# Experts of a decoder layer in tiles of 256 rows, gate and up made transposed, first weights loaded per tile

## What was changed

The experts' rows come in tiles of 256 (`ET`), filled up to a multiple of 256; of 72 places in the tables 71 tiles are run. Gate and up are made turned: a 128 x 128 block of the first weights is the stationary operand and the tile's 256 turned rows are the moving one, so that the hidden values come out as the second product needs them, and the turn of the hidden rows and its copy go. Gate and up are made in two halves of 256 hidden units, with the second product of the tile before and the turn of the next tile's rows between them. A tile's first weights (1 MB) are loaded for it from DRAM into a ring of four, on the queue that loads its rows; the loads during the scan go. The results of a tile are added in two indirect DMAs of 128 rows, each still waiting for the one before.

```diff
@@ -35,13 +35,14 @@
 RG = 128
 LKV, CD = 120, 128
 NE, MD = 8, 512
-SLOTT = 2 * B * T // P + NE
+ET = 2 * P
+CAP = B * T + ET
+SLOTT = 2 * B * T // ET + NE
 TB = 8
 EPS = 1e-5
 EXP_HALF = 0.6065306597126334
 CUMS = 21
 RW = C + 2
-CAP = B * T + P
 GT = 2 * TT
...
@@ -55,7 +56,7 @@
         coef_d = dram("coef_d", (B, Q, T, NC6 * G))
         bg_d = dram("bg_d", (B * T, 2 * C))
         o_d = dram("o_d", (B, Q, T, G))
-        xs_d = dram("xs_d", (NE * CAP + P, RW))
+        xs_d = dram("xs_d", (NE * CAP + ET, RW))
         x2_d = dram("x2_d", (B * T + P, C))
 
         def sb(name, shape, dt=F32):
...
@@ -64,9 +65,7 @@
 
         ident = sb("ident", [P, P])
         nident = sb("nident", [P, P])
-        w13 = sb("w13", [P, NE * CC * 2 * MD])
         s_const = nc.alloc_semaphore("s_const")
-        s_w13 = nc.alloc_semaphore("s_w13")
         s_params = nc.alloc_semaphore("s_params")
         zero = sb("zero", [P, RW])
         ids = sb("ids", [P, NT + 1], I32)
...
@@ -796,12 +794,8 @@
                         sp.dma_start(kv[here, s * TB * NKV:(s + 1) * TB * NKV].rearrange("p (t n) g -> p t (n g)", t=TB),
                                      kv_v[there, bass.ds(row, TB)]).then_inc(ld[s], 16)
 
-                def others(i):
-                    sp.dma_start(w13[:, bass.ds(i * (2 * MD), 2 * MD)], w13_v[bass.ds(i * P, P)]).then_inc(s_w13, 16)
-
                 for s in range(2):
                     load(s * TB, s)
-                others(0)
                 for dst, src in loads:
                     sp.dma_start(dst, src, allow_slow_non_contiguous=True).then_inc(s_params, 16)
                 with sp.Fori(1, NBK // 2) as i:
...
@@ -810,7 +804,6 @@
                         done = sp.snap(row - TB)
                         sp.wait_ge(prod_ok[1], done)
                         load(row, s)
-                    others(i)
 
             @block.gpsimd
             def _(pool):
...
@@ -1143,12 +1136,14 @@
                     if isinstance(j, int) and 2 <= j < 6:
                         others(j - 2)
                     if isinstance(j, int) and j == 5:
-                        sp.dma_start(xs_d[NE * CAP:], zero[:]).then_inc(padded_ok, 16)
+                        sp.dma_start(xs_d[NE * CAP:].rearrange("(t p) f -> p t f", p=P),
+                                     zero[:].unsqueeze(1).broadcast_to([P, 2, RW])).then_inc(padded_ok, 16)
                 rounds(sp, load)
                 sp.wait_ge(end_ok, 1)
                 for e in range(NE):
-                    row = sp.value_load(end_row[0:1, e:e + 1], min_val=0, max_val=NE * CAP - P)
-                    sp.dma_start(xs_d[bass.ds(row, P)], zero[:]).then_inc(padded_ok, 16)
+                    row = sp.value_load(end_row[0:1, e:e + 1], min_val=0, max_val=NE * CAP - ET)
+                    sp.dma_start(xs_d[bass.ds(row, ET)].rearrange("(t p) f -> p t f", p=P),
+                                 zero[:].unsqueeze(1).broadcast_to([P, 2, RW])).then_inc(padded_ok, 16)
                 sp.wait_ge(padded_ok, 16 * (NE + 1))
 
             @block.tensor
...
@@ -1570,9 +1565,9 @@
                 wait(dve, "pt", B * (TT * SG))
                 then(dve.tensor_copy(j_row[:], j_int[:]))
                 then(dve.tensor_tensor(cnt[:], rank[0:1, GT], first_row[0:1], ALU.subtract))
-                then(dve.tensor_scalar(cnt[:], cnt[:], float(P - 1), None, ALU.add))
+                then(dve.tensor_scalar(cnt[:], cnt[:], float(ET - 1), None, ALU.add))
                 then(dve.tensor_copy(cnt_i[:], cnt[:]))
-                then(dve.tensor_scalar(cnt_i[:], cnt_i[:], -P, None, ALU.bitwise_and))
+                then(dve.tensor_scalar(cnt_i[:], cnt_i[:], -ET, None, ALU.bitwise_and))
                 then(dve.tensor_copy(padded[:], cnt_i[:]))
                 last_tile, k, n = padded, 0, 1
                 while n < NE:
...
@@ -1589,6 +1584,7 @@
                 then(dve.tensor_scalar(row_f[:], row_f[:], float(NE * CAP), None, ALU.min))
                 then(dve.tensor_copy(tile_rows[:], row_f[:]))
                 then(dve.tensor_scalar(te[:], te[:], float(NE - 1), None, ALU.min))
+                then(dve.tensor_copy(tile_experts[:], te[:]))
                 pair = te[:].rearrange("p (n k) -> p n k", k=2)
                 dve.tensor_copy(te_before[:, 0:1], te[:, 0:1])
                 dve.tensor_copy(te_before[:, 1:], pair[:, 0:SLOTT // 2 - 1, 1])
...
@@ -1600,7 +1596,7 @@
             @block.gpsimd
             def _(pool):
                 pool.iota(e_int[:], pattern=[[1, NE]], base=0, channel_multiplier=0).then_inc(m_const, 1)
-                pool.iota(j_int[:], pattern=[[P, SLOTT]], base=0, channel_multiplier=0).then_inc(m_const, 1)
+                pool.iota(j_int[:], pattern=[[ET, SLOTT]], base=0, channel_multiplier=0).then_inc(m_const, 1)
                 pool.memset(ones[:], 1.0)
                 pool.memset(before[:], 1.0).then_inc(S["own"], 1)
                 pool.wait_ge(S["own"], 1)
...
@@ -1680,22 +1676,25 @@
             return nc.alloc_semaphore(name)
 
         MC = MD // P
-        x = sb("e_x", [P, 2, C])
-        x_t = sb("e_x_t", [P, 2, CC, P])
-        h = sb("e_h", [P, 2, MD])
-        h_t = sb("e_h_t", [P, 2, MC, P])
-        y = sb("e_y", [P, 2, C])
+        ER = ET // P
+        LAST = SLOTT - 2
+        x = sb("e_x", [P, 2, ER, C])
+        x_t = sb("e_x_t", [P, 2, CC, ET])
+        h = sb("e_h", [P, 2, 2 * ET])
+        h_t = sb("e_h_t", [P, 2, MC, ET])
+        y = sb("e_y", [P, 2, ER, C])
         MR = 4
-        to = sb("e_to", [P, MR, 2], U32)
-        xt_p = ps("e_xt_p", [P, 512])
-        ht_p = ps("e_ht_p", [P, MC, P])
-        gate_p = [ps(f"e_gate_p{i}", [P, MD]) for i in range(2)]
-        up_p = [ps(f"e_up_p{i}", [P, MD]) for i in range(2)]
-        y_p = [ps(f"e_y_p{i}", [P, 512]) for i in range(2)]
+        w13 = sb("e_w13", [P, MR, CC, 2 * MD])
+        to = sb("e_to", [P, MR, ER, 2], U32)
+        xt_p = ps("e_xt_p", [P, CC, ET])
+        gate_p = [ps(f"e_gate_p{i}", [P, 2, ET]) for i in range(2)]
+        up_p = [ps(f"e_up_p{i}", [P, 2, ET]) for i in range(2)]
+        y_p = [ps(f"e_y_p{i}", [P, ER, C]) for i in range(2)]
         ld = [sem(f"e_ld{i}") for i in range(2)]
+        w_ld = [sem(f"e_w_ld{i}") for i in range(MR)]
         to_ld = [sem(f"e_to_ld{i}") for i in range(MR)]
-        xt, xt_ok, gate_m, up_m, silu_ok, h_ok, ht, ht_ok, y_m, y_ok, added, passed = (
-            sem("e_" + n) for n in "xt xt_ok gate_m up_m silu_ok h_ok ht ht_ok y_m y_ok added passed".split())
+        xt, xt_ok, gate_m, up_m, silu_ok, h_ok, y_m, y_ok, added, passed = (
+            sem("e_" + n) for n in "xt xt_ok gate_m up_m silu_ok h_ok y_m y_ok added passed".split())
 
         def wait(eng, sem_, value):
 
...
@@ -1705,36 +1704,40 @@
         def tiles(eng, body, experts_of=lambda i: None):
-            def pair(q, half, before, after):
+            def pair(q, half, before, here=2):
                 i = eng.snap(q * 2 + half) if not isinstance(q, int) else q * 2 + half
                 j = [eng.snap(i * 2 + s) if not isinstance(i, int) else i * 2 + s for s in range(2)]
                 e = experts_of(i)
-                for s in range(2):
-                    body(j[s], s, i, before or s == 1, after or s == 0, e, q, half * 2 + s)
+                for s in range(here):
+                    body(j[s], s, i, before or s == 1, here == 2, e, q, half * 2 + s)
 
             NQ = SLOTT // MR
-            pair(0, 0, False, True)
-            pair(0, 1, True, True)
+            pair(0, 0, False)
+            pair(0, 1, True)
             with eng.Fori(1, NQ - 1) as q:
                 for half in range(2):
-                    pair(q, half, True, True)
-            pair(NQ - 1, 0, True, True)
-            pair(NQ - 1, 1, True, False)
+                    pair(q, half, True)
+            pair(NQ - 1, 0, True)
+            pair(NQ - 1, 1, True, 1)
 
         with nc.Block() as block:
             @block.sync
             def _(sp):
+                w13_v = d["L0_ffn_moe_w13"].rearrange("e (c p) n -> e p c n", p=P)
+
                 def load(j, s, i, before, after, e, q, m):
                     wait(sp, xt, j - 1)
                     row = sp.value_load(tile_rows[0:1, bass.ds(j, 1)], min_val=0, max_val=NE * CAP)
-                    sp.dma_start(x[:, s], xs_d[bass.ds(row, P), 0:C]).then_inc(ld[s], 16)
-                    wait(sp, added, (j - MR + 1) * 16)
-                    sp.dma_start(to[:, m].bitcast(F32), xs_d[bass.ds(row, P), C:RW]).then_inc(to_ld[m], 16)
+                    sp.dma_start(x[:, s], xs_d[bass.ds(row, ET), 0:C].rearrange("(t p) c -> p t c", p=P)).then_inc(ld[s], 16)
+                    own = sp.value_load(tile_experts[0:1, bass.ds(j, 1)], min_val=0, max_val=NE - 1)
+                    wait(sp, up_m, (j - MR + 1) * 2)
+                    sp.dma_start(w13[:, m], w13_v[bass.ds(own, 1)].rearrange("o p c n -> p (o c) n")).then_inc(w_ld[m], 16)
+                    wait(sp, added, (j - MR + 1) * (16 * ER))
```

(116 more changed lines are left out.)

## What the kernel has to compute

```python
def _moe_forward(x, moe_router, moe_w13, moe_w2):      # 8 experts, top 2, width 512
    x_flat = x.reshape(b * s, d)
    router_logits = jnp.einsum('td,de->te', x_flat, moe_router)
    topk_logits, topk_idx = jax.lax.top_k(router_logits, TOP_K)
    topk_weights = jax.nn.softmax(topk_logits, axis=-1).astype(x.dtype)
    ...
    sort_idx = jnp.argsort(expert_ids, axis=0)
    x_sort = x_flat[token_ids_sort]
    group_sizes = jnp.bincount(expert_ids, length=NUM_EXPERTS).astype(jnp.int32)
    w13_out = jax.lax.ragged_dot(x_sort, moe_w13, group_sizes)
    gate, up = jnp.split(w13_out, [MOE_DIM], axis=-1)
    hidden = jax.nn.silu(gate) * up
    out_dispatch = jax.lax.ragged_dot(hidden, moe_w2, group_sizes)
    out_flat = jnp.zeros_like(x_flat).at[token_ids_sort].add(out_dispatch * w_sort[:, None], mode='drop')
    return out_flat.reshape(b, s, d)
...
x = _layernorm(x + _L0_attn_ref(...), axis=-1)
x = _layernorm(x + _L0_xattn_ref(x, ctx_512, ctx_512, ...), axis=-1)
x = _layernorm(x + _L0_ffn_ref(x, L0_ffn_moe_router, L0_ffn_moe_w13, L0_ffn_moe_w2), axis=-1)
```

## Baseline

| what | before |
|---|---|
| median of 3 runs (lowest to highest) | 3354.11 us (3351.69 to 3355.86) |
| profiled execution: own time, span | 3354.76 us, 3352.8 us |
| busy: PE, DVE, POOL, ACT | 3030.1, 2328.7, 1951.9, 976.8 us |
| experts: first and last start of the second product | 2500.6 us, 3285.1 us |
| experts, 2580 to 3200 us: PE busy, granted clock | all of the time, 1.00 |
| the same stretch: share of the DMA engines, moved | 0.29, about 45 GB/s |
| last stage: 3294.00 us to the end | about 59 us |

### Profiler output for the unedited kernel

How to read it: one execution, slowest core, us unless ns; L and a number is a source line. 1 busy time by engine, 2 the same in 40 slices (tenths; PEclk the granted TensorE clock), 3 DMA queues, 4 the chain that set the end, 5 groups by cost and what they waited for, 6 DMA issues and landing times. The chain is left out here.

```text
span 3352.8 us, 56268 instructions
## 1 busy us (share of the span) xinstructions
PE 3030.1 (90%) x16590; PEld 1687.5 (50%) x16591; DVE 2328.7 (69%) x4582; ACT 976.8 (29%) x2134; POOL 1951.9 (58%) x1967
## 2 busy tenths in 40 slices
PE   7999968999999999999969999999959999999991
PEld 6888842333333333333336666666636666666661
DVE  5888868888888888888759999999842322223226
ACT  5788840000000000000036566566511111111111
POOL 4666669889988998898834555655522222222220
PEclk9999989999999999999979999999979999999996
DMA  3555551221122112211123333333322223222226
GB/s 115 182 171 170 181 173 48 58 65 50 50 58 70 50 50 58 64 50 50 35 85 118 97 106 116 112 103 96 95 80 46 46 44 46 45 45 46 44 46 208
DMA packets 310644, 282.68 MB, mean 84 GB/s; under 512 B 72513, under 2 KB 292161, under 8 KB 310593
## 3 DMA queue, kind: packets, MB, share of 16 engines
q1 hardware_dynamic: 263104, 222.13, 22.8%
q0 software_dynamic: 25728, 34.75, 6.0%
q10 hardware_dynamic: 21760, 25.17, 2.2%
HBM read 153.64 MB, written 128.33 MB: 84 GB/s over the span
## 5 line engine op out<-in xcount | busy, mean ns | idle before, releaser
L896 PE MATMUL sc_state<-sc_z,nident 64*64 64x512 f32 x2040 | 546.7, 604 | 91.5 <-POOL sc_z L840 72.6
L840 POOL TENSOR_TENSOR sc_z<-sc_u,sc_coef 128x512 f32<-128x512 f32 x510 | 539.3, 1057 | 127.0 <-DVE sc_u L881 127.0
L896 PE MATMUL sc_state<-sc_x,ident 64*64 64x512 f32 x2048 | 553.0, 610 | 30.4 <-POOL sc_x L819 21.1
L1819 POOL DMA_INDIRECT x_d<-e_y,e_to x136 | 212.2, 1560 | 598.3 <-ACT e_y L1800 576.4
L819 POOL TENSOR_TENSOR sc_x<-sc_kv 128x512 f32<-128x512 f32 x512 | 541.4, 1058 | 13.1 <-DMA sc_kv<-coef_d 13.1
L896 PE MATMUL sc_o_p<-sc_r_prod,ident 64*64 64x512 f32 x2048 | 524.8, 589 | 0.8 <-issue 0.8
L874 DVE TENSOR_TENSOR sc_prod<-sc_state,sc_coef 128x512 f32<-128x512 f32 x510 | 352.1, 690 | 212.5 <-PE sc_state L896 202.1
L1834 DVE COPY e_h_t<-e_ht_p 128x512 f32<-128x512 f32 x136 | 94.1, 692 | 418.4 <-PE e_ht_p L1765 418.4
L966 ACT COPY sc_o<-sc_o_p 128x256 f32<-128x256 f32 x64 | 20.7, 375 | 1203.7 <-PE sc_o_p L896 1203.7
L896 PEld LDWEIGHTS sc_state<-sc_z,nident 64*64 64x64 f32 x2040 | 124.5, 131 | 488.7 <-issue 488.1
L858 DVE TENSOR_TENSOR sc_r_prod<-sc_state,sc_coef 128x512 f32<-128x512 f32 x512 | 348.5, 681 | 1.7 <-PE sc_state L896 1.7
(11 more groups left out here) (245 smaller groups left out, 5352.1 us busy)
## 6 DMA issues: line engine op xcount, KB each, us to landing
coef_d<-coef SPq DMA_DIRECT2D x64, 768.0 KB, 4.5
sc_coef<-coef_d SPq DMA_DIRECT2D x32, 1024.0 KB, 5.6
e_x<-xs_d SPq DMA_DIRECT2D x136, 128.0 KB, 2.0
sc_kv<-coef_d SPq DMA_DIRECT2D x64, 256.0 KB, 6.5
bg_in<-bg_d SPq DMA_DIRECT2D x32, 512.0 KB, 3.8
m_send_row<-x_d SPq DMA_DIRECT2D x64, 256.0 KB, 3.0
x_in<-in_x_dram SPq DMA_DIRECT2D x32, 256.0 KB, 5.2
bg_d<-gate SPq DMA_DIRECT2D x64, 128.0 KB, 1.7
```

Source lines behind the costliest of these rows:

```text
L840: pool.tensor_tensor(wide(z[:, h]), by_i(u[:, :, h]), by_j(coef[:, slot(r, B_)]), ALU.mult).then_inc(z_ok[h], 1)
L896: last = pe.matmul(dst[to * HP:(to + 1) * HP], weights[rows, row * HP:(row + 1) * HP], src[rows], start=start, stop=stop, skip_group_check ...
L1819: pool.indirect_dma_start(x2_d, bass.IndirectOffsetOnAxis(to[:, m, 0:1], 0), y[:, s], None, compute_op=ALU.add).then_inc(added, 16)
```

## A guess before measuring

The prediction took the chained adds, lengthened by the loads, to set the pace: 71 x 11.3 = 802 us, with 10 us at the ends, some 20 to 25 us slower. It forecast 3376 us, 3331 to 3425 holding 8 times in 10.

## Measured

Change in run time: -0.52%.

The changed kernel takes 3335.61 us (median of 5 runs, 3335.30 to 3340.55) against 3354.06 us before (also 5 runs): 0.9948 of the time, with a 95% interval of 0.9936 to 0.9961. It is 18.5 us faster.

The account below looks back on a forecast made before the run.

Parts of the forecast that it names:

- TensorE's sum: Experts stage: without the hidden turn 256 rows need 10.76 us, 71 tiles 764 us, 27 less; kernel about 3336 us.
- The two ends: Ends of the experts stage: waiting for the first tile's first weights costs some 3 us, two adds after a longer last tile about 6.
- the length of a pair of adds: Experts stage: a tile's two chained adds take 11.3 us, over TensorE's 10.76; 71 tiles make 802 us; held likeliest.
- The 9.54 us for two adds: Chained adds of a tile: starts 4.77 us apart with nothing else moving, so two take 9.54, 1.2 under TensorE's 10.76.
- The 1.8 us for the weights: Adds beside each tile's 1 MB load: sharing the DMA engines lengthens one add of each pair by 1.8 us, an estimate.
- the mechanism: Experts stage: loads sharing the DMA engines lengthen the chained adds until these, not TensorE, set the pace, at 11.3 us per tile.

## Looking back

### Why the prediction was wrong

**The main cause.** The kernel became faster because TensorE, which waits for nothing in the middle of the experts stage, no longer turns the hidden rows. It needs 5.40 us for 128 rows instead of 5.82. With only that turn put back into the changed kernel the time rose by 60 us (3400.84 us, on a chip where the kernel before took 3356.26 and the changed kernel with first weights loaded for four tiles only 3340.49, by its ratio as fast as the change). Padding gives back more than half: 71 tiles of 256 are 142 half tiles instead of 136, and six more at 5.82 us, since the 60 us count the turn in all 142, are 35 us. So whole tiles save 25 us: 136 x 5.82 = 791.5 became 71 x 10.80 = 766.8. The first and last tiles differ from whole ones and save 4.7 more: from the first gate to the last second product 795.1 us became 765.7. The ends take 10.7 back: the first gate comes 4.0 us later (2.7 of it waiting for the first weights), and the way from the last second product to the last stage is 17.0 us instead of 10.3. 24.7 + 4.7 - 10.7 is 18.7 us, and 18.5 were measured.

**TensorE's sum: right, with some luck in its last digit.** The prediction took a tile of 256 rows at 10.76 us and 3336 us as the time if TensorE set the pace. The tile took 10.80 and the kernel 3335.6. Blocks of 128 x 128 weights with 256 moving columns cost per column what 512 had cost: 1.73 us for eight matmuls against 1.72 for four of twice the width. The two ends were put at 3 and 6 us and came at 4.0 and 6.7. That the sum agrees to half a us is luck: tiles and ends cost about 4.5 us more than it had, and the first and last tiles, which it counted as whole, 4.7 less.

**The step that failed: the length of a pair of adds.** The prediction held it likeliest that the two chained adds of a tile would need 11.3 us, 9.54 for themselves and 1.8 for the tile's 1 MB of weights, and set the pace in TensorE's place. Left to themselves they need 10.4 us with the weights (4.74 from issue to landing of the first, 4.06 for the second, and 0.79 from each landing to the next issue), so TensorE's 10.80 still sets the pace. The 0.5 us by which 11.3 exceeds 10.8, times 71 tiles, is nearly the whole miss of 40 us (3376 forecast). Two terms were off, one each way:

- The 9.54 us for two adds, twice the 4.77 of the kernel's last two adds with nothing else moving, were 0.6 too few. With first weights loaded for four tiles only, the pair needs 10.1 us in the middle of the stage: 4.79 and 3.77 from issue to landing, and twice 0.79. The missing part is in the first add. The load of 256 KB of rows, issued about 1 us after it, moves beside it. In the last tiles of that run, where no rows are loaded any more, the second add starts 4.5 to 4.7 us after the first instead of 5.59.
- The 1.8 us for the weights were the main error: 1 MB per tile costs the pair about 0.3 us. The first add is not lengthened by it at all (4.74 us from issue to landing, against 4.79 with no weights), the second by 0.29 (4.06 against 3.77). The packets show why. Counted from the issue of the first add (medians), the rows move from 2.1 to 3.7 us, the first add's own data from 3.2 to 4.4, the weights, which were issued behind the rows on the same queue, from 4.0 to 8.5, and the second add's data from 7.7 to 9.3. Most of the weights thus move in the time between the two adds' own data, in which the chain moves nothing. The prediction had them start with the first add; they were issued 2.4 us after it.

**What the forecast had right in it: the edge is near.** The adds sit 0.4 us per tile under TensorE. With half a MB more per tile the second add took 5.80 us from issue to landing, the pair 11.83, and the kernel 3406.61 us; with a whole MB more 7.19, 13.12 and 3494.42 us (one run). In that last kernel the weights move up to 11.6 us after the issue of the first add, into the second add's data (9.3 to 11.9). Then nearly every add waits for the one before. So the mechanism exists, and the change stays on the good side of it by little. On the other side taking the weights' loads away after the first four tiles saved nothing (0.9954 of before, 0.9937 to 0.9972, against 0.9948 for the change): below the edge the chain costs no time. That two buffers for the results, which let TensorE run ahead of the adds, are the reason was not tried.

The sharing itself is told in the Trainium skill, page "DMA: Bandwidth & Descriptors", section "Queues, rings and completion order": each DMA engine takes turns between its queues, a packet at a time. The runs agree that loads on one queue lengthen adds on another (3.77, 4.06, 5.80 and 7.19 us for the second add with 0, 1, 1.5 and 2 MB of weights per tile), but do not show the turns themselves; which add is hit depends on when the load's packets come.

### What to carry to other kernels

Where an engine without idle time sets the pace, lay out a product so that its result comes in the orientation that the next product needs, and count the padding of bigger tiles against the gain: here 60 us gained, 35 given back. A serial chain that runs beside the bound engine is sized from its members in the middle of the stage, not from a quiet end, and a new load is charged to the member whose own data it meets: look up when the packets of both move, not only when they are issued. When two engines show the same pace, make one of them lighter and heavier: what moves the time sets it.

### What the runs showed of the hardware

Loads of 128 x 128 f32 weights cost TensorE nothing at 256 moving columns: a load takes 0.19 us and a matmul follows every 0.216 (1.73 us for eight), and weight loads were busy 88.07 of 100 us under matmuls that had no gap. The Trainium skill, page "TensorE: Matmul & The Clock Gate", section "The mechanism", says in its list of what overlaps that a weight load overlaps matmuls in flight only in another group of rows; in the paragraph above it says that a load into the background weight buffer is pulled ahead too. For these full blocks the trace differs from the list, since 0.19 + 0.21 one after the other would make 3.2 us of eight; it agrees with the paragraph in the overlap, and whether that buffer is the way no run here shows. The measurement decides.

An indirect add of 128 rows of 1 KB is mostly waiting: with first weights loaded for four tiles only, the second add of a tile lands 3.77 us after its issue (median), and its own data move in 1.3 us of these, from 2.1 to 3.4 us after the issue.

The response of the time to more loads is steep once the chain is over the edge: nothing for the first MB per tile, then 66 us for half a MB and 154 us for one, on the same chip.
